# Choosing nine tokens per expert: eight-largest searches and a running count in place of all-pairs ranks

**Profile.** How to read it: one execution, slowest core, us unless ns; L and a number is a source line. 1 busy time by engine, 2 the same in 40 slices (tenths; PEclk the granted TensorE clock), 3 DMA queues, 4 the chain that set the end, 5 groups by cost and what they waited for, 6 DMA issues and landing times.

```text
span 434.5 us, 8767 instructions
## 1 busy us (share of the span) xinstructions
PE 403.5 (93%) x3488; PEld 347.7 (80%) x3488; DVE 289.3 (67%) x582; ACT 188.9 (43%) x444; POOL 80.1 (18%) x54
## 2 busy tenths in 40 slices
PE   8999988999999697899999999998999979799997
PEld 5768877888887565889989999997976667589993
DVE  0396267857788967749975996997964976740112
ACT  1486576456667167632333345134033343103113
POOL 0244044606671604200000002000000220020000
PEclk9989899999999999899999999999999989879999
DMA  8817010100120103564441455471000000005822
GB/s 297 330 50 226 25 50 0 50 2 25 51 74 2 27 23 95 161 207 136 107 145 45 145 158 148 130 259 63 2 0 2 3 4 2 2 0 152 262 72 98
DMA packets 15400, 39.39 MB, mean 91 GB/s; under 512 B 2744, under 2 KB 3768, under 8 KB 15232
## 3 DMA queue, kind: packets, MB, share of 16 engines
q1 hardware_dynamic: 13776, 37.46, 27.7%
q10 hardware_dynamic: 1584, 1.38, 0.9%
HBM read 37.62 MB, written 1.20 MB: 89 GB/s over the span
## 4 chain that ended last, share of the span: by engine, by line
PE 75%; DVE 14%; ACT 5%; issue 3%; POOL 1%; DMA 1%; DVEq 0%; ACTq 0%
PE ring L703 11%; PE ring L704 9%; PE ring L705 9%; PE acc L703 5%; PE acc L704 4%; PE acc L705 4%; PE ring L1186 4%; PE ring L1197 4%; PE ring L693 3%; PE ring L832 2%; PE ring L680 2%; PE ring L761 2%; ACT region_x L1369 2%; DVE region_x L1575 1%; PE ring L888 1%
## 5 line engine op out<-in xcount | busy, mean ns | idle before, releaser
L703 PE MATMUL ring<-hn_hi,w_hi 128*128 128x304 f32 x256 | 82.7, 323 | 4.0 <-POOL w_lo L2127 1.5
L704 PE MATMUL ring<-hn_lo,w_hi 128*128 128x304 f32 x256 | 78.3, 306 | 0.0
L705 PE MATMUL ring<-hn_hi,w_lo 128*128 128x304 f32 x256 | 77.9, 304 | 0.0
L703 PEld LDWEIGHTS ring<-hn_hi,w_hi 128*128 128x128 f32 x256 | 48.9, 191 | 8.7 <-POOL w_lo L2127 3.1
L703 PE MATMUL acc<-act_hl,w_hi 128*128 128x304 f32 x160 | 49.4, 309 | 4.2 <-POOL act_hl L2156 2.4
L704 PEld LDWEIGHTS ring<-hn_lo,w_hi 128*128 128x128 f32 x256 | 49.0, 191 | 0.1
L705 PEld LDWEIGHTS ring<-hn_hi,w_lo 128*128 128x128 f32 x256 | 49.0, 192 | 0.0
L704 PE MATMUL acc<-act_hl,w_hi 128*128 128x304 f32 x160 | 48.3, 302 | 0.0
L705 PE MATMUL acc<-act_hl,w_lo 128*128 128x304 f32 x160 | 48.1, 301 | 0.0
L2127 POOL TENSOR_TENSOR w_lo<-raw,w_hi 128x1024 fp32r<-128x1024 f32 (+1 forms) x16 | 36.5, 2289 | 53.1 <-ACT w_hi L1296 53.0
L1878 DVE TENSOR_TENSOR act_hl<-region_x 128x1216 fp32r<-128x1216 f32 x32 | 44.8, 1419 | 0.3
(11 more groups left out here) (252 smaller groups left out, 792.8 us busy)
## 6 DMA issues: line engine op xcount, KB each, us to landing
raw<-in_pieces SPq DMA_DIRECT2D x26, 512.0 KB, 3.9
region_x<-onehot_rows SPq DMA_DIRECT2D x56, 152.0 KB, 3.9
region_x<-in_mlp SPq DMA_DIRECT2D x9, 512.0 KB, 4.7
raw<-in_mlp SPq DMA_DIRECT2D x7, 512.0 KB, 3.8
region_x<-in_patches SPq DMA_DIRECT2D x6, 288.0 KB, 5.8
csb<-in_csb SPq DMA_DIRECT2D x1, 1514.0 KB, 13.2
raw<-in_pieces SPq DMA_DIRECT2D x4, 256.0 KB, 2.9
out<-region_x SPq DMA_DIRECT2D x4, 256.0 KB, 2.0
```

Of the source, the lines that this page charges most:

```text
L703: mm(out, w[0][cols_w], x[0][cols_x], start=start, stop=False)
L704: mm(out, w[0][cols_w], x[1][cols_x], start=False, stop=False)
L705: return mm(out, w[1][cols_w], x[0][cols_x], start=False, stop=stop)
```

**Old kernel.**

- time, median of 3 runs: 434.2 us (431.52 to 438.37)
- profiled execution: its own time, its span: 436.5 us, 434.5 us
- busy: PE, PEld, DVE, ACT, POOL: 403.5, 347.7, 289.3, 188.9, 80.1 us
- chain that ended last, by engine: PE 75%, DVE 14%, ACT 5%, issue 3%
- routing scores start (chain): 366.47 us
- first expert product starts (chain): 390.61 us
- expert layers end (chain): 422.06 us

**Reference program.**

```python
def _L1_ffn_ref(x, choice_w, w1, w2):
    B, S, D = x.shape
    E = choice_w.shape[0]
    k = S * N_EXPERT_CAPACITY // E
    probs = softmax(einsum('bsd,ed->bse', x, choice_w), axis=-1)
    G, I = jax.lax.top_k(swapaxes(probs, -1, -2), k)
    x_in = take_along_axis(x[:, None, :, :], I[..., None], axis=2)
    h = silu(einsum('bekd,edf->bekf', x_in, w1))
    x_mlp = einsum('bekf,efd->bekd', h, w2)
    b_idx = jnp.arange(B)[:, None, None]
    return zeros_like(x).at[b_idx, I].add(G[..., None] * x_mlp)
```

**Change tried.** The ranks from all-pairs comparisons go. VectorE searches the eight largest of a row of 38, replaces them by -1, searches again, replaces the ninth, marks what was replaced, and a running count along the row gives each taken token a slot from 1 to 9 (0 for the others, so `iota` starts at 1). The routing product has 64 columns for each group, 8 of them real. `pspread` holds one or two blocks of 32 columns for each group instead of all 128, and the product `probs_t` is done in blocks of 32 rows. The third `x_tok` tile and the transposition of the weights move behind `probs_t`, among the residual products; all three `keep_busy` counts there are dropped or halved. `pick` is compared straight from PSUM in two halves, the copy of the weights follows it, and the gather goes in the order of the halves.

```diff
...
 E3, F3, CAP = 8, 512, S * 2 // 8
+RC = 64
 GRP = ((0, 114), (114, 114), (304, 114), (418, 114), (228, 76), (532, 76))
 BY_HALF = (0, 1, 4, 2, 3, 5)
+FIRST_BLOCK = (0, 0, 2, 2, 1, 3)
+BLOCKS = (1, 2, 1, 2, 1, 1)
 RING = 4
...
     add("dve", "route")
-    for g2 in range(3):
-        add("act", "x_tok", g2)
+    add("act", "x_tok", 0)
+    add("act", "x_tok", 1)
     add("dve", "probs_t")
+    add("act", "x_tok", 2)
     add("dve", "rank_t")
-    for g in range(6):
+    for g in BY_HALF:
         add("dve", "gather", g)
...
                 for kc in range(KC):
-                    last = mm(p[0:n, gi * E3:(gi + 1) * E3], hn[:, kc, t0:t0 + n], choice3[:, kc, :],
+                    last = mm(p[0:n, gi * RC:(gi + 1) * RC], hn[:, kc, t0:t0 + n], choice3[:, kc, :],
                               start=(kc == 0), stop=(kc == KC - 1))
             last.then_inc(tiles_filled, 1)
-            for g2 in range(3):
+            def tokens_of(g2):
                 p = open_tile("x_tok", g2)
...
                 last.then_inc(tiles_filled, 1)
+
+            tokens_of(0)
+            tokens_of(1)
             p = open_tile("probs_t")
-            keep_busy(2)
             pe.wait_ge(spread_done, 1)
             for gi, (_, r) in enumerate(GRP):
-                last = mm(p[:, 0:S], pspread[0:r, gi], const("pos_of")[0:r, :], start=(gi == 0), stop=(gi == 5))
+                for x in range(BLOCKS[gi]):
+                    at = 32 * (FIRST_BLOCK[gi] + x)
+                    last = mm(p[at:at + 32, 0:S], pspread[0:r, gi, 32 * x:32 * x + 32], const("pos_of")[0:r, :],
+                              start=(gi in (0, 2) or x == 1), stop=(gi > 3 or gi in (1, 3) and x == 0))
             last.then_inc(tiles_filled, 1)
+            tokens_of(2)
             p = open_tile("rank_t")
-            keep_busy(5)
             residual(2)
+            pe.wait_ge(dve_evac, evacuated("probs_t"))
+            mm(p[0:GMAX, 0:128], pt[:, 0:GMAX], ident, start=True, stop=True)
+            mm(p[0:GMAX, 128:256], constb("ident")[0:GMAX, 0:GMAX], constb("other_image")[0:GMAX, :],
+               start=False, stop=True, skip_group_check=True)
             residual(3)
             pe.wait_ge(rank_done, 1)
-            for i in range(2):
-                mm(p[0:GMAX, i * 128:(i + 1) * 128], pt[:, i * GMAX:(i + 1) * GMAX], ident,
-                   start=True, stop=(i == 0))
-            mm(p[0:GMAX, 128:256], constb("ident")[0:GMAX, 0:GMAX], constb("other_image")[0:GMAX, :],
-               start=False, stop=True).then_inc(tiles_filled, 1)
+            mm(p[0:GMAX, 128:256], pt[:, GMAX:2 * GMAX], ident, start=False, stop=True,
+               skip_group_check=True).then_inc(tiles_filled, 1)
             first = open_tile("gather", 0)
-            keep_busy(6, first)
-            pe.wait_ge(pick_done, 1)
+            keep_busy(3, first)
             pe.wait_ge(act_evac, evacuated("x_tok", 2))
-            for g, (t0, r) in enumerate(GRP):
+            for g in BY_HALF:
+                t0, r = GRP[g]
+                pe.wait_ge(pick_done, t0 // HT + 1)
                 p = open_tile("gather", g) if g else first
...
                         low_part(n)
-            for own, rule in ((0, ALU.is_gt), (S // 2, ALU.is_le)):
-                here = const("position")[:, own:own + S // 2]
-                last = V.tensor_tensor(settled[own // (S // 2)], here.unsqueeze(2).to_broadcast([128, S // 2, S // 2]),
-                                       here.unsqueeze(1).to_broadcast([128, S // 2, S // 2]), rule)
-            last.then_inc(settled_set, 1)
+            V.memset(ninth, -2.0).then_inc(ninth_set, 1)
             for hf in range(2):
...
             for r, a, b in both:
-                last = V.tensor_reduce(psum3[0:r, a:b, 0], p[0:r, a * E3:b * E3].rearrange("p (g n) -> p g n", n=E3),
+                last = V.tensor_reduce(psum3[0:r, a:b, 0], p[0:r, a * RC:b * RC].rearrange("p (g n) -> p g n", n=RC)[:, :, 0:E3],
                                        AXX, ALU.max)
             settle(last)
             for r, a, b in both:
-                last = V.tensor_tensor(pwork[0:r, a:b, :], p[0:r, a * E3:b * E3].rearrange("p (g n) -> p g n", n=E3),
+                last = V.tensor_tensor(pwork[0:r, a:b, :], p[0:r, a * RC:b * RC].rearrange("p (g n) -> p g n", n=RC)[:, :, 0:E3],
                                        psum3[0:r, a:b, :].to_broadcast([r, b - a, E3]), ALU.subtract)
...
             for r, a, b in both:
-                n = b - a
-                last = V.tensor_tensor(pspread[0:r, a:b].rearrange("p g (b e) -> p g b e", e=E3),
-                                       probs[0:r, a:b, :].unsqueeze(2).to_broadcast([r, n, B, E3]),
-                                       image_of[0:r, a:b].unsqueeze(3).to_broadcast([r, n, B, E3]), ALU.mult)
+                n, images_of = b - a, 8 if a == 0 else 4
+                last = V.tensor_tensor(pspread[0:r, a:b, 0:images_of * E3].rearrange("p g (b e) -> p g b e", e=E3),
+                                       probs[0:r, a:b, :].unsqueeze(2).to_broadcast([r, n, images_of, E3]),
+                                       image_of[0:r, a:b, 0:images_of].unsqueeze(3).to_broadcast([r, n, images_of, E3]),
+                                       ALU.mult)
             last.then_inc(spread_done, 1)
...
             dve.wait_ge(dve_evac, evacuated("probs_t"))
-            hs = S // 2
-            rules = (ALU.is_gt, ALU.is_ge)
-
-            def compared(out, own, others, rule):
-                n, m = own.stop - own.start, others.stop - others.start
-                return V.tensor_tensor(out, pt[:, others].unsqueeze(1).to_broadcast([128, n, m]),
-                                       pt[:, own].unsqueeze(2).to_broadcast([128, n, m]), rule)
-
-            own = [slice(hs * x, hs * x + hs) for x in range(2)]
-            for x in range(2):
-                compared(above[:, own[x], :], own[x], slice(0, S), rules[x])
-            for x in range(2):
-                last = compared(other_rule[x], own[x], own[x], rules[1 - x])
-            settle(last)
-            dve.wait_ge(settled_set, 1)
-            for x in range(2):
-                last = V.copy_predicated(above[:, own[x], own[x]], settled[x].bitcast(I32), other_rule[x])
-            settle(last)
-            ranks = pt[:, GMAX:2 * GMAX].rearrange("p (i s) -> p i s", i=3)
-            settle(V.tensor_reduce(ranks[:, 0], above, AXX, ALU.add))
-            V.tensor_copy(ranks[:, 1:3], ranks[:, 0:1].to_broadcast([128, 2, S])).then_inc(rank_done, 1)
+            p_be = pt[:, 0:S]
+            settle(V.max(out=top8, in_=p_be))
+            settle(V.match_replace(out=rest8, in_to_replace=top8, in_values=p_be, imm_value=-1.0))
+            settle(V.max(out=next8, in_=rest8))
+            dve.wait_ge(ninth_set, 1)
+            settle(V.tensor_copy(ninth[:, 0:1], next8[:, 0:1]))
+            settle(V.match_replace(out=rest9, in_to_replace=ninth, in_values=rest8, imm_value=-1.0))
+            settle(V.tensor_scalar(taken, rest9, 0.0, None, ALU.is_lt))
+            settle(V.tensor_tensor_scan(slot, const("ones")[:, 0:S], taken, 0.0, ALU.mult, ALU.add))
+            V.tensor_tensor(pt[:, GMAX:2 * GMAX].rearrange("p (i s) -> p i s", i=3),
+                            slot.unsqueeze(1).to_broadcast([128, 3, S]), taken.unsqueeze(1).to_broadcast([128, 3, S]),
+                            ALU.mult).then_inc(rank_done, 1)
             dve.wait_ge(tiles_filled, filled("rank_t"))
-            p = bank("rank_t")
-            V.tensor_copy(ptt[0:GMAX, :], p[0:GMAX, 0:256]).then_inc(dve_evac, 1)
-            dve.wait_ge(dve_evac, evacuated("rank_t"))
-            V.tensor_tensor(pick[0:GMAX, :].rearrange("p (a c) -> p a c", c=CAP),
-                            ptt[0:GMAX, 128:256].unsqueeze(2).to_broadcast([GMAX, 128, CAP]),
-                            const("iota")[0:GMAX, :].unsqueeze(1).to_broadcast([GMAX, 128, CAP]),
-                            ALU.is_equal).then_inc(pick_done, 1)
-            for g, (t0, r) in enumerate(GRP):
+            for hf in range(2):
+                mine = slice(64 * hf, 64 * hf + 64)
+                last = V.tensor_tensor(pick[0:GMAX, :].rearrange("p (a c) -> p a c", c=CAP)[:, mine, :],
+                                       bank("rank_t")[0:GMAX, 128:256][:, mine].unsqueeze(2).to_broadcast([GMAX, 64, CAP]),
+                                       const("iota")[0:GMAX, :].unsqueeze(1).to_broadcast([GMAX, 64, CAP]), ALU.is_equal)
+                last.then_inc(pick_done, 1)
+            V.tensor_copy(ptt[0:GMAX, 0:128], bank("rank_t")[0:GMAX, 0:128]).then_inc(dve_evac, 1)
+            for g in BY_HALF:
+                t0, r = GRP[g]
                 dve.wait_ge(tiles_filled, filled("gather", g))
...
-            pool.wait_ge(pick_done, 1)
+            pool.wait_ge(pick_done, 2)
+            pool.wait_ge(dve_evac, evacuated("rank_t"))
             G.tensor_tensor(pickw[0:GMAX, :].rearrange("p (a c) -> p a c", c=CAP),
...
     first = [t0 // S for t0, _ in GRP]
```

(29 more changed lines are left out.)

**Outcome.** Run time went down by 1.4%.

The changed kernel takes 427.9 us (median of 4 runs, 426.89 to 430.18) where the kernel before took 435.1 us (median of 4 runs, 431.52 to 438.37). The ratio is 0.9856 with a 95% interval of 0.9813 to 0.9899: about 1.4% faster. The profiled execution took 426.89 us with a span of 424.8 us. One run in what follows, 435.09 us with the searches put alone into the kernel before, is slow, over 1.5% above the fastest run of its kernel, and is left out of that kernel's times.

A forecast was written before the change was run, and what follows sets the result against it. The prediction took the routing-to-experts chain of small steps on two engines, with TensorE waiting inside it, as the bound. Its terms, +0.3 us for routing included, summed to -5.7 us (1.3%): 428.5 us, range 424.5 to 432 us.

The forecast's parts named there:

- the weights' product: Product after the spread of the weights: it loads narrower weights, about -0.3 us.
- the pick by halves: Pick ahead of the gather, 1.36 us behind a copy: half of it, straight from PSUM, releases the gather, -1.1 us.
- softmax and spread, up to the weights' product: Spread of the weights, 1.02 us, ahead of their product: half the elements, about -0.45 us.
- up to the turn of the ranks or slots: TensorE's wait ahead of transposing the ranks, 3.11 us: waiting ends some 2.6 us earlier.
- the turn: Transposition ahead of the pick: two of the four transposing matmuls of 1.20 us are left over, -0.6 us.
- gather: Gather, 5.60 us at clock 0.73: with TensorE's wait gone, most of the clock comes back, about -0.9 us.
- the chain between routing and experts: Small steps on two engines from routing scores to first expert product: any shortening comes straight off the end.
- the eight steps in place of the ranks: Eight dependent steps of 38 to 114 elements, estimated at 2.5 us, replace the ranks' 5.7 us.
- TensorE would then set the moment itself: Before the turn: token transpositions, both residual groups and the turn of the weights occupy TensorE some 3.4 us.
- The routing product with 64 columns: Routing product at the chain's start: 64 columns instead of 8 cost +0.3 us.
- The strongest way to slower: Searches and replacements take 2 us each, chain 9.5 us instead of 5.7, gather at low clock: about 437 us.
- The rival: Posed in the experiments, no chance given: 64-column routing product keeps the clock up; alone, stretch 21 us or less.

**Why the prediction was right in its time, and short in its sum.**

The prediction said 428.5 us, from a chain 5.7 us shorter; the changed kernel took 427.9 us, ratio 0.9856 (0.9813 to 0.9899). The stretch it summed, from the first routing product to the first expert product, shrank by 8.25 us in the profiles (24.14 to 15.89 us), so against them the terms were too small by a third. The ratio of the times comes to 6.3 us (4.4 to 8.1), nearer to the 5.7. That the forecast time is off by only 0.6 us is in part luck, then: the terms left out made the stretch shorter, and the average execution gained less than the pair of profiles. Why it gained less is not shown; where the clock happens to fall is a candidate (below).

**The main cause is the shorter search for the nine tokens, with the clock that it gives back.** With the searches and the running count put alone into the kernel before, the stretch fell by 5.6 us and the kernel took 430.3 us, ratio 0.9872 (0.9814 to 0.9929). With the ranks put back into the changed kernel the stretch grew by 4.8 us, and the ratio to the kernel before was 0.9942 (0.9911 to 0.9973). Of the 5.6 us, 3.1 are the time between the weights' product and the turn of the ranks (6.07 to 2.98 us), and 2.2 are the same turn, filler and gather products at the full clock. The clock was low at the turn of the ranks or at the gather in all three profiles with the all-pairs ranks and in none of the five with the searches. How much it gives back is less certain: with the ranks kept and only the routing product made 64 columns wide, it fell behind the same wait of 3.1 us but was back before the gather, which took 3.91 us.

The other 2.7 us of the 8.25 are mainly the weights' product in blocks of 32 columns (1.16 us less than with the searches alone) and the pick by halves (0.96 us less). With the halved spread and the blocks undone in the changed kernel the stretch grew by 4.6 us, almost as much as with the ranks put back. But only some 1.6 us of that are work, and 2.9 us are a clock that fell in that profile. The blocks put alone into the kernel before were not measured.

By the chain of waits, in microseconds:

| part of the stretch | before | searches alone | changed | predicted change |
|---|---|---|---|---|
| routing product | 2.28 | 2.29 | 2.35 | +0.3 |
| softmax and spread, up to the weights' product | 3.43 | 2.93 | 2.55 | -0.45 |
| weights' product | 1.31 | 1.53 | 0.37 | -0.3 |
| up to the turn of the ranks or slots | 6.07 | 2.98 | 3.07 | -2.6 |
| the turn | 1.31 | 0.70 | 0.42 | -0.6 |
| pick, up to the gather | 2.56 | 1.89 | 0.93 | -1.1 |
| gather | 5.13 | 4.18 | 4.15 | -0.9 |
| product for the way back | 2.05 | 2.05 | 2.05 | 0 |

Step by step:

- That the chain between routing and experts comes straight off the end was right. The time from the first expert product to the end is 43.9 us in both profiles.
- That the eight steps in place of the ranks cost about 2.5 us was near: 2.0 us from the first search to the slots, 2.3 us with the copy ahead of them. The reading that TensorE would then set the moment itself was right: the slots are ready at 372.72 us and TensorE turns them at 373.32, behind 3.07 us of its own products. The estimate was 3.4.
- The step that failed is the weights' product, sized at -0.3 us; it measured -0.94 (1.31 to 0.37 us), the largest of the misses. The twelve products with 128 weight columns took 1.53 us at the full clock, 0.13 us each; the sixteen with 32 columns, in four column blocks, take 0.36 us, 0.02 us each. The work left out is 1.2 us (in the kernel before, part of it ran under filler products ahead, so that the chain counts 1.31 us). It was priced as a narrower weight load alone. But the loads of different blocks overlap: in the changed kernel each of the sixteen loads lasts 0.11 us, and all sixteen together 0.28 us. The Trainium skill, "TensorEngine Tiling (Array Packing)", section "Key Properties", says that different tiles can load weights and multiply in parallel. The 0.02 us agree, and the products took a quarter of the time with more instructions.
- The clock was seen in one place and missed in another. The gather's 5.13 us became 4.15 us, as forecast. But the granted clock had fallen to 0.50 already at about 368.7 us, at the end of the routing product, before any long wait, and held the weights' product back by half a microsecond (3.43 us against 2.93 at the full clock). The filler products ahead of the gather ran at 0.50 too and held the gather back by 0.7 us behind the finished pick (2.56 us against 1.89 at the full clock). Neither was in the sum; the second is most of what the pick's term lacked.
- The pick by halves, straight from PSUM, was sized well: undoing it in the changed kernel cost 1.1 us at an unchanged clock.
- The routing product with 64 columns was to cost 0.3 us; it costs 0.07. In both forms the weight loads fill nearly all of its time (2.22 us of loads in 2.28 and in 2.33 us of products).
- The strongest way to slower needed searches and replacements of 2 us each. A search takes 0.20 us and a replacement 0.27 us with its load of values.

The rival, that the wide routing product and the clock it keeps are the main cause, falls. Put alone into the kernel before, it shortened the stretch by 1.6 us, and the clock still fell behind the wait for the ranks. Whether the width of that product is what keeps the clock up at this place stays open. With 8 columns the clock fell there in two profiles (the kernel before, and the changed kernel made narrow) and stayed up in one (the searches alone); with 64 it stayed up in all five. There is one profile of each kernel, and the clock can differ where the instructions don't. With the ranks put back into the changed kernel it fell at 372.1 us, among products that are the same as in the changed kernel behind the same wait of 1.7 us, and stayed down until 375.5 us. TensorE's path from the weights' product to its next wait took 4.6 us there, against 3.07 us for the same products in the changed kernel.

**What to carry to other kernels.**

Where two engines hand a short chain to and fro ahead of a long dense stage, price each link at the clock that the waits in it leave: a link that is shortened can also give back time in the links behind it, here 2.2 us on top of 3.1 in the profiles. Give that part a wide margin, since the clock differs between executions. When a handful of largest values of a short row is wanted, a few search and replace instructions of 0.2 to 0.3 us each can take the place of an all-pairs comparison, which works on the square of the row's length: here 2.0 us in place of 5.7 for 128 rows of 38. After such a change look at who releases the next step: here it is TensorE's own residual products, with the slots ready 0.6 us before the turn, so a still faster search should bring nothing more unless these move too (argued from the profile, not measured).

**What the runs showed of the hardware.**

- The granted clock can go to its lower level (0.50, 1.2 GHz) in one execution and stay up in another, with the same instructions on TensorE and the same wait of 1.7 us ahead of them. In the changed kernel, and in the one with the pick in one piece, it stayed at 1.00. With the ranks put back, where nothing differs on TensorE up to that place, it was down from 372.1 to 375.5 us. With a spread longer by 0.47 us and a wait of 2.16 us it fell to half for some 7 us, and 2.9 us were lost; whether the longer wait did it is not shown.
- The clock also fell at the end of the routing product of the kernel before, while TensorE was busy: in the windows from 367.4 to 370.4 us it is busy 1.00 us in each 1.00, and the clock goes from 1.00 over 0.65 to 0.50 (us; busy of PE, PEld, DVE, ACT, POOL; PEclk):

```profile
367.40:368.40 1.00, 1.00 (x14) 1.00 (x13) 0.03 (x1) 0.00 (x0) 0.00 (x0) 1.00 0.00 0
368.40:369.40 1.00, 1.00 (x9) 1.00 (x9) 0.54 (x4) 0.01 (x1) 0.00 (x0) 0.65 0.00 0
369.40:370.40 1.00, 1.00 (x7) 0.98 (x6) 0.57 (x5) 0.86 (x3) 0.00 (x0) 0.50 0.00 0
```

- Twelve loads of 128 columns of f32 weights took 1.41 us together at the full clock, one every 0.12 us, and 2.64 us at half, one every 0.22 us; a single load lasts longer (0.19 and 0.33 us), as they overlap. The Trainium skill, "TensorE: Matmul & The Clock Gate", section "LDWEIGHTS (loading the stationary operand)", has the time of a load grow with its columns; by its formula 128 of them take about 107 ns, an estimate. The first pace lies near that. The second shows that the loads slow with the clock as well.
